# A decoder layer on one core: accumulated sums in the last batch's by-head exponentials, key blocks copied on their own, and a new order of all work

## The diff under test

Four things: in the last batch the eight by-head exponentials of an odd tile write their row sums with `accum_out`, and `xn` on VectorE then skips the sum over that tile; ScalarE waits for the reciprocal of the tile four before, whose sums lie in the same place. The copy of the keys becomes a unit `kb` of its own, which no longer stands behind the transposed values; in the last batch it stands ahead of the norm `ln2`. GpSimd's scaling in `mix` is given a second operation, times 1.0. All orders are new; below are those of the last batch's cross-attention and of `mix` beside it.

```diff
@@ UNITS
...
-    ("kv", 3, (), dict(pe=360, dve=397)),
+    ("kb", 3, (), dict(dve=389)),
+    ("kv", 3, (), dict(pe=350, dve=393)),
...
-    ("ln2", 3, (1,), dict(dve=395, do=396, pool=122)),
+    ("ln2", 3, (1,), dict(dve=400, do=401, pool=121)),
...
-    ("mix", 2, (1,), dict(dve=398, pool=123)),
+    ("mix", 2, (1,), dict(dve=402, pool=125)),
...
-    ("xn", 3, (0, 0), dict(dve=401, pool=124)),
+    ("xn", 3, (0, 0), dict(dve=405, pool=123)),
...
-    ("xn", 3, (3, 1), dict(dve=417, pool=131)),
+    ("xn", 3, (3, 1), dict(dve=421, pool=132)),
...
-    ("xs", 3, (0, 1), dict(act=440, dve=400)),
+    ("xs", 3, (0, 1), dict(act=440, dve=404)),
...
-    ("xs", 3, (2, 1), dict(act=446, dve=407)),
+    ("xs", 3, (2, 1), dict(act=447, dve=411)),
...
-    ("xs", 3, (3, 1), dict(act=454, dve=413)),
+    ("xs", 3, (3, 1), dict(act=454, dve=415)),
...
@@ xs on ScalarE
+                    act.wait_ge(xrec_ready, n - 3)
                     for h in range(8):
                         at = slice(h * L, (h + 1) * L)
-                        ins = act.activation(x_tile(n)[:, at], bank(unit)[:, at], ACT.Exp, bias=xmax[:, n % 4, h:h + 1])
+                        ins = act.activation(x_tile(n)[:, at], bank(unit)[:, at], ACT.Exp, bias=xmax[:, n % 4, h:h + 1],
+                                             accum_out=xsum[:, n % 4, h:h + 1])
...
@@ kv on VectorE
-            def kv(b):
-
-
-                unit = ("kv", b, ())
-                wait_filled(dve, unit)
+            def kb(b):
+
                 if b:
-
                     wait_filled(dve, ("xs", b - 1, (NT - 1, 0)))
                     wait_filled(dve, ("xs", b - 1, (NT - 1, 1)))
                 else:
+                    for gg in range(2):
+                        wait_emptied(dve, ("kf", 0, (gg,)))
                     dve.wait_ge(consts_set, 1)
                 for h in range(4):
                     ins = dve.tensor_scalar(kblk[32 * h:32 * h + 32, :, h % 2, :], kf[32 * h:32 * h + 32, :, b, 0, :],
                                             D ** -0.5, None, ALU.mult)
                 ins.then_inc(kblk_ready, 1)
+
+            def kv(b):
+
+                unit = ("kv", b, ())
+                wait_filled(dve, unit)
...
@@ xn on VectorE
-                link(dve.tensor_reduce(xsum[:, n % 4, :], x_tile(n).rearrange("p (h l) -> p h l", h=8),
-                                       AX_X, ALU.add))
+                if not exp_by_head(n):
+                    link(dve.tensor_reduce(xsum[:, n % 4, :], x_tile(n).rearrange("p (h l) -> p h l", h=8),
+                                           AX_X, ALU.add))
...
@@ mix on GpSimd
-                    ins = pool.tensor_scalar(mix_r[:, c, :], mix_r[:, c, :], mu_sb[:, 0, c:c + 1], None, ALU.mult)
+                    ins = pool.tensor_scalar(mix_r[:, c, :], mix_r[:, c, :], mu_sb[:, 0, c:c + 1], 1.0, ALU.mult, ALU.mult)
```

More of the change, by code:

```diff
@@ new lines @@
+    ("fc", 1, (1,), dict(pe=242, dve=272)),
+    ("fc", 2, (0,), dict(pe=329, dve=368)),
+    ("fc", 2, (1,), dict(pe=344, dve=384)),
+    ("fc", 3, (0,), dict(pe=381, dve=422)),
+    ("fc", 3, (1,), dict(pe=389, dve=428)),
+    ("feat", 0, (), dict(act=21, dve=21)),
+    ("first", 0, (0,), dict(pe=9, act=7, dve=10)),
+    ("first", 0, (1,), dict(pe=10, act=8, dve=11)),
+    ("fk", 0, (0,), dict(pe=160, act=198, pool=51)),
+    ("fk", 0, (1,), dict(pe=192, act=233, pool=62)),
+    ("fk", 1, (0,), dict(pe=258, act=325, pool=89)),
@@ new lines @@
+    ("fk", 1, (1,), dict(pe=288, act=351, pool=100)),
+    ("fk", 2, (0,), dict(pe=358, act=433, pool=122)),
+    ("fk", 2, (1,), dict(pe=368, act=443, pool=129)),
+    ("fk", 3, (0,), dict(pe=391, act=463)),
+    ("fk", 3, (1,), dict(pe=395, act=466)),
+    ("fr", 0, (0,), dict(pe=168, act=212)),
+    ("fr", 0, (1,), dict(pe=206, act=253)),
+    ("fr", 1, (0,), dict(pe=272, act=332)),
+    ("fr", 1, (1,), dict(pe=299, act=365)),
+    ("fr", 2, (0,), dict(pe=361, act=437)),
+    ("fr", 2, (1,), dict(pe=376, act=455)),
@@ new lines @@
+    ("fr", 3, (0,), dict(pe=392, act=465)),
+    ("fr", 3, (1,), dict(act=467)),
+    ("frv", 3, (1,), dict(pe=396)),
+    ("fv", 0, (0,), dict(pe=183, dve=207, sp=37)),
+    ("fv", 0, (1,), dict(pe=217, dve=239, sp=41)),
+    ("fv", 1, (0,), dict(pe=276, dve=307, sp=52)),
+    ("fv", 1, (1,), dict(pe=311, dve=345, sp=54)),
+    ("fv", 2, (0,), dict(pe=366, dve=409, sp=57)),
+    ("fv", 2, (1,), dict(pe=390, dve=432, sp=58)),
+    ("fv", 3, (0,), dict(pe=394, dve=435, sp=59)),
+    ("fv", 3, (1,), dict(dve=436, sp=60)),
@@ L88 @@
+    ("kb", 0, (), dict(dve=82)),
+    ("kb", 1, (), dict(dve=183)),
+    ("kb", 2, (), dict(dve=289)),
+    ("kb", 3, (), dict(dve=389)),
+    ("kf", 0, (0,), dict(pe=46, act=62)),
+    ("kf", 0, (1,), dict(pe=57, act=77)),
+    ("kv", 0, (), dict(pe=71, dve=77)),
+    ("kv", 1, (), dict(pe=182, dve=205)),
+    ("kv", 2, (), dict(pe=259, dve=292)),
+    ("kv", 3, (), dict(pe=350, dve=393)),
     ("ld", 0, (1,), dict(sp=4)),
@@ L143 @@
-    ("load", 0, ("fc",), dict(sp=14)),
+    ("ln1", 1, (1,), dict(dve=37, pool=8)),
+    ("ln1", 2, (0,), dict(dve=61, pool=24)),
+    ("ln1", 2, (1,), dict(dve=86, pool=38)),
+    ("ln1", 3, (0,), dict(dve=256, pool=76)),
+    ("ln1", 3, (1,), dict(dve=262, pool=80)),
+    ("ln2", 0, (0,), dict(dve=98, pool=25)),
+    ("ln2", 0, (1,), dict(dve=106, pool=27)),
+    ("ln2", 1, (0,), dict(dve=196, pool=55)),
+    ("ln2", 1, (1,), dict(dve=204, pool=59)),
+    ("ln2", 2, (0,), dict(dve=305, pool=90)),
@@ new lines @@
+    ("ln2", 2, (1,), dict(dve=314, pool=92)),
+    ("ln2", 3, (0,), dict(dve=397, do=398, pool=120)),
+    ("ln2", 3, (1,), dict(dve=400, do=401, pool=121)),
+    ("ln3", 0, (0,), dict(dve=157, pool=45)),
+    ("ln3", 0, (1,), dict(dve=180, pool=52)),
+    ("ln3", 1, (0,), dict(dve=264, pool=79)),
+    ("ln3", 1, (1,), dict(dve=278, pool=87)),
+    ("ln3", 2, (0,), dict(dve=370, pool=112)),
+    ("ln3", 2, (1,), dict(dve=386, pool=116)),
+    ("ln3", 3, (0,), dict(dve=423, do=424, pool=133)),
+    ("ln3", 3, (1,), dict(dve=430, do=431, pool=134)),
@@ L178 @@
[L178 to L181, removed]
+    ("load", 0, ("rest",), dict(sp=8)),
+    ("load", 0, ("x1",), dict(sp=6)),
+    ("mix", 0, (0,), dict(dve=171, pool=48)),
+    ("mix", 0, (1,), dict(dve=191, pool=56)),
+    ("mix", 1, (0,), dict(dve=282, pool=82)),
+    ("mix", 1, (1,), dict(dve=311, pool=93)),
+    ("mix", 2, (0,), dict(dve=378, pool=117)),
@@ new lines @@
+    ("mix", 2, (1,), dict(dve=402, pool=125)),
+    ("mix", 3, (0,), dict(dve=427)),
+    ("mix", 3, (1,), dict(dve=433)),
+    ("mix_rec", 3, (0,), dict(dve=429)),
+    ("mix_rec", 3, (1,), dict(dve=434)),
+    ("op", 0, (0, 0), dict(pe=54, dve=66)),
+    ("op", 0, (0, 1), dict(pe=58, dve=71)),
+    ("op", 0, (1, 0), dict(pe=88, dve=97)),
+    ("op", 0, (1, 1), dict(pe=92, dve=103)),
+    ("op", 1, (0, 0), dict(pe=133, dve=152)),
+    ("op", 1, (0, 1), dict(pe=141, dve=160)),
+    ("op", 1, (1, 0), dict(pe=174, dve=195)),
@@ new lines @@
+    ("op", 1, (1, 1), dict(pe=175, dve=199)),
+    ("op", 2, (0, 0), dict(pe=230, dve=259)),
+    ("op", 2, (0, 1), dict(pe=241, dve=269)),
+    ("op", 2, (1, 0), dict(pe=271, dve=304)),
+    ("op", 2, (1, 1), dict(pe=279, dve=312)),
+    ("op", 3, (0, 0), dict(pe=323, dve=360)),
+    ("op", 3, (0, 1), dict(pe=331, dve=372)),
+    ("op", 3, (1, 0), dict(pe=354, dve=396)),
+    ("op", 3, (1, 1), dict(pe=356, dve=399)),
+    ("op_last", 3, (1, 0), dict(pe=355)),
+    ("op_last", 3, (1, 1), dict(pe=357)),
@@ L209 @@
-    ("pv", 0, (0, 0), dict(act=155, dve=140)),
-    ("pv", 0, (0, 1), dict(act=158, dve=141)),
+    ("pt", 1, (0, 0), dict(pe=205, act=248)),
+    ("pt", 1, (0, 1), dict(pe=207, act=252)),
+    ("pt", 1, (1, 0), dict(pe=215, act=261)),
+    ("pt", 1, (1, 1), dict(pe=216, act=262)),
+    ("pt", 1, (2, 0), dict(pe=227, act=278)),
+    ("pt", 1, (2, 1), dict(pe=229, act=281)),
+    ("pt", 1, (3, 0), dict(pe=234, act=286)),
+    ("pt", 1, (3, 1), dict(pe=235, act=287)),
+    ("pt", 2, (0, 0), dict(pe=298, act=363)),
@@ new lines @@
+    ("pt", 2, (0, 1), dict(pe=301, act=369)),
+    ("pt", 2, (1, 0), dict(pe=310, act=378)),
+    ("pt", 2, (1, 1), dict(pe=312, act=381)),
+    ("pt", 2, (2, 0), dict(pe=327, act=397)),
+    ("pt", 2, (2, 1), dict(pe=328, act=399)),
+    ("pt", 2, (3, 0), dict(pe=332, act=406)),
+    ("pt", 2, (3, 1), dict(pe=333, act=407)),
+    ("pt", 3, (0, 0), dict(pe=372, act=446)),
+    ("pt", 3, (0, 1), dict(pe=374, act=448)),
+    ("pt", 3, (1, 0), dict(pe=377, act=449)),
+    ("pt", 3, (1, 1), dict(pe=378, act=450)),
@@ new lines @@
+    ("pv", 2, (0,), dict(pe=320)),
+    ("pv", 2, (0, 0), dict(act=391, dve=359)),
+    ("pv", 2, (0, 1), dict(act=393, dve=361)),
+    ("pv", 2, (1,), dict(pe=337)),
+    ("pv", 2, (1, 0), dict(act=412, dve=377)),
+    ("pv", 2, (1, 1), dict(act=414, dve=379)),
+    ("pv", 3, (0,), dict(pe=380)),
+    ("pv", 3, (0, 0), dict(act=452, dve=417)),
+    ("pv", 3, (0, 1), dict(act=453, dve=420)),
+    ("pv", 3, (1,), dict(pe=387)),
```

(96 more changed lines are left out.)

524 lines of the change are left out of this document (163 added, 361 removed).

## The computation

```python
sim = jnp.einsum('bnkh,bmhk->bnhm', q, k)  # self-attention
attn = jax.nn.softmax(sim * scale, axis=1)
o = jnp.einsum('bnhm,bmhv->bnhv', attn, v)
...
v, k, q = (_feature_map(x, fm_w, fm_b) for x in (v, k, q))  # cross-attention: concat(exp(z), exp(-z))
scores = jnp.einsum('nqhd,nkhd->nhqk', q, k) / jnp.sqrt(jnp.float32(EMBED))
attn = jax.nn.softmax(scores, axis=-1)                      # over the 64 context tokens
out = jnp.einsum('nhql,nlhd->nqhd', attn, v)
...
x = x + _L0_attn_ref(_layernorm(x, axis=-1), ...)
x = x + _L0_xattn_ref(ctx_1024, ctx_1024, _layernorm(x, axis=-1), ...)
x = x + _L0_ffn_ref(_layernorm(x, axis=-1), ...)
```

## Baseline

| what | before |
|---|---|
| time, median of 3 runs | 436.59 us (436.24 to 436.9) |
| time of the profiled execution | 436.38 us |
| span of the profiled execution | 434.6 us |
| busy: TensorE, VectorE, ScalarE, GpSimd | 422.4, 364.6, 302.7, 152.8 us |
| 380 to 390 us, busy: TensorE, VectorE, ScalarE, GpSimd | 8.79, 8.04, 3.44, 4.99 us |
| 390 to 400 us, the same | 8.00, 9.63, 6.86, 6.04 us |
| 400 to 410 us, the same | 9.76, 7.83, 6.84, 4.17 us |
| 410 to 420 us, the same | 8.69, 8.03, 4.23, 2.76 us |

### One profiled run, no edit

One profiled execution on the slowest core, in us unless ns is written; L12 is line 12 of the kernel. 1 busy time (PEld: TensorE's weight loads), 2 busy tenths in 40 slices (PEclk: granted clock), 3 DMA queues, 4 the chain that ended last, 5 costly groups with the idle time before them and its releaser, 6 DMA issues.

```text
span 434.6 us, 8203 instructions
## 1 busy us (share of the span) xinstructions
PE 422.4 (97%) x2724; PEld 273.0 (63%) x2724; DVE 364.6 (84%) x666; ACT 302.7 (70%) x766; POOL 152.8 (35%) x199
## 2 busy tenths in 40 slices
PE   7999999999999999999999999999999999888998
PEld 5654463566556764586665775566666765476777
DVE  5788867979999977779999978799989877589775
ACT  3878888687798685656887676667786777338632
POOL 2532114115233334146242531515531233346410
PEclk9999999999999999999999999999999999998999
DMA  7667053545210012600046001440622000000002
GB/s 257 225 203 243 2 181 147 180 143 185 77 48 2 2 49 99 214 29 0 15 157 204 17 2 62 132 145 4 222 93 74 1 2 2 0 2 1 26 2 72
DMA packets 22593, 38.23 MB, mean 88 GB/s; under 512 B 2840, under 2 KB 7704, under 8 KB 22296
## 3 DMA queue, kind: packets, MB, share of 16 engines
q1 hardware_dynamic: 22552, 37.71, 25.8%
HBM read 23.02 MB, written 14.68 MB: 87 GB/s over the span
## 4 chain that ended last, share of the span: by engine, by line
PE 93%; DVE 2%; ACT 2%; POOL 1%; issue 1%; ACTq 0%; DVEq 0%
PE av_bank L934 26%; PE s_pair L920 10%; PE m_bank L865 9%; PE m_bank L869 8%; PE m_bank L994 3%; PE m_bank L1110 3%; PE m_bank L1098 3%; PE m_bank L1188 3%; PE m_bank L1163 2%; PE m_bank L1012 2%; PE av_bank L879 2%; PE m_bank L954 2%; PE m_bank L969 2%; PE m_bank L1127 2%; PE m_bank L1218 2%; PE m_bank L978 2%
## 5 line engine op out<-in xcount | busy, mean ns | idle before, releaser
L1238 ACT ACTIVATE e_sb<-s_pair,nmax 128x512 f32<-128x512 f32 x256 | 174.0, 691 | 62.4 <-DVE nmax L1480 59.5
L1480 DVE TENSOR_REDUCE nmax<-s_pair 128x2 f32<-128x1024 f32 x128 | 153.1, 1214 | 24.7 <-PE s_pair L920 24.1
L934 PE MATMUL av_bank<-e_sb,v_sb 128*64 128x512 f32 x512 | 119.3, 601 | 1.7 <-DVE ot_lo L1492 1.4
L1785 POOL TENSOR_TENSOR v_sb<-v_sb,rsum 128x256 f32<-128x256 f32 x64 | 39.1, 613 | 135.5 <-DVE rsum L1488 134.4
L934 PEld LDWEIGHTS av_bank<-e_sb,v_sb 128*64 128x64 f32 x512 | 32.9, 136 | 62.7 <-issue 55.4
L920 PE MATMUL s_pair<-q_st,k_st 64*128 64x512 f32 x256 | 53.7, 463 | 0.6 <-issue 0.4
L1238 ACT ACTIVATION_READ_ACCUMULATOR e_sb<-s_pair,nmax 128x1 f32 x256 | 53.1, 207 | 0.0
L920 PEld LDWEIGHTS s_pair<-q_st,k_st 64*128 64x128 f32 x256 | 22.3, 184 | 39.9 <-issue 20.1
L1812 POOL TENSOR_TENSOR sx<-sx,xrec 128x512 f32<-128x512 f32 x24 | 24.9, 1043 | 44.4 <-DVE xrec L1669 44.4
L1794 POOL TENSOR_TENSOR rstd<-veps,power 128x2 f32<-128x2 f32 x24 | 16.9, 703 | 46.6 <-DVE veps L1548 46.4
L865 PE MATMUL m_bank<-wo_hi,ot_hi 128*128 128x256 f32 x112 | 31.8, 290 | 0.0
(11 more groups left out here) (209 smaller groups left out, 828.7 us busy)
## 6 DMA issues: line engine op xcount, KB each, us to landing
q_st<-q_parts SPq DMA_DIRECT2D x31, 256.0 KB, 3.9
k_st<-k_parts SPq DMA_DIRECT2D x31, 256.0 KB, 3.7
k_parts<-qkt_hi SPq DMA_DIRECT2D x7, 512.0 KB, 3.1
k_parts<-qkt_lo SPq DMA_DIRECT2D x7, 512.0 KB, 4.1
q_parts<-qkt_hi SPq DMA_DIRECT2D x8, 256.0 KB, 2.0
q_parts<-qkt_lo SPq DMA_DIRECT2D x8, 256.0 KB, 2.3
out<-x_sb SPq DMA_DIRECT2D x7, 256.0 KB, 2.2
x_sb<-in_x SPq DMA_DIRECT2D x3, 512.0 KB, 4.6
```

The costliest lines, as they stand in the source:

```text
L934: mm = pe.matmul(av_bank[n % AV_BANKS][64 * par:64 * par + 64, :], v_sb[:, m, 2 * p + par, :], e_sb[:, (4 * q + 2 * i + par) % E_RING, :], ...
L1238: act.activation(e_sb[:, g % E_RING, :], s_pair[k // 2][:, k % 2, :], ACT.Exp, bias=nmax[:, g % 8:g % 8 + 1], accum_out=esum[:, q % 4, k:k ...
L1480: dve.tensor_reduce(nmax[:, at:at + 2], s_pair[i][:, :, :], AX_X, ALU.max, negate=True)\
L1785: pool.tensor_tensor(v_sb[:, m:m + 2, 2 * p:2 * p + 2, :], v_sb[:, m:m + 2, 2 * p:2 * p + 2, :], rsum[:, q % 4, :].rearrange("p (m h) -> p ...
```

## Forecast, written ahead of the run

TensorE, nearly gapless to 380 us, then the last cross-attention's chain through VectorE, ScalarE and GpSimd (386 to 414 us). Added 13.3 us, less 6.3 slack, 2.1, 0.7 and 0.5, gives 3.7 more: 440.3 us, range 435.5 to 443.5.

## On the chip

The kernel needs nearly the same time, 0.29% less.

| what | before | after |
|---|---|---|
| time, median | 436.41 us (435.65 to 436.9, 6 runs) | 434.56 us (434.38 to 435.58, 6 runs) |
| time and span of the profiled execution | 436.38, 434.6 us | 434.58, 432.8 us |
| busy: TensorE, VectorE, ScalarE, GpSimd | 422.4, 364.6, 302.7, 152.8 us | 420.2, 361.5, 305.8, 147.3 us |
| 390 to 410 us, ScalarE busy | 13.70 us | 17.17 us |

The ratio after to before is 0.9971, with a 95% interval of 0.9961 to 0.9981: faster by 1.85 us.

A forecast was written before the change was run, and what follows sets the result against it.

The forecast's parts named there:

- the accumulator's price: Last cross-attention, ScalarE: 0.42 us more per small exponential, a tile from 1.8 to 5.1 us, 13.3 us over four tiles.
- the other way: Last cross-attention: accumulating costs 0.1 us a head, ScalarE's idle time swallows it, 434.5 us; chance of faster 0.22.
- GpSimd's work behind the first tile: Last cross-attention: work no longer ahead of the first tile on GpSimd helps towards 434.5 us; no size of its own.
- The early copies: Key and value copies leave the chain between 386.63 and 389.65 us: 2.1 of 3.0 us won.
- The missing sum: Last odd tile of the cross-attention: its sum leaves VectorE, 0.7 us won.
- The new orders ahead of 380 us: Up to 380 us TensorE has hardly a gap, so new orders win little: 0.5 us allowed.

## Looking back

### Why the prediction was wrong

It said 440.3 us and slower; the kernel took 434.56 us, faster by 1.85.

**The step that failed: the accumulator's price.** A sum in the accumulator adds a short read behind each exponential. The prediction took the self-attention's exponentials of 512 columns, added the durations of the exponential (691 ns) and of the read (207 ns) as if nothing overlapped, and set these 0.90 us against 0.48 us, which a copy of 512 columns takes from its start to the start of the next instruction. The difference, 0.42 us, it charged to each of the small exponentials by head: 13.3 us for four tiles (32 times 0.42 is 13.4), twice the 6.3 us that ScalarE had idle there. But the two records do overlap, in the trace of the kernel before as well (ScalarE's timeline: start, duration, instruction):

```profile
159.44 0.69 ACT L1238 ACTIVATE e_sb<-s_pair,nmax 128x512 f32<-128x512 f32 x1
160.01 0.21 ACT L1238 ACTIVATION_READ_ACCUMULATOR e_sb<-s_pair,nmax 128x1 f32 x1
160.10 0.70 ACT L1238 ACTIVATE e_sb<-s_pair,nmax 128x512 f32<-128x512 f32 x1
```

The read starts 0.57 us behind the start of its exponential, and the next exponential 0.09 us behind the start of the read: 0.66 us from start to start, not 0.90. An exponential of 512 columns from PSUM with a bias and without a sum (`qf`, 393.27 to 393.84 us before) takes 0.57 us from start to start, so the sum costs 0.09 us there. At 64 columns it is the same: 0.20 us without and 0.29 with the sum. Four tiles cost 3.0 us, and ScalarE was idle for 2.8 us of the 20 between 390 and 410 us even then. A term of 13.3 us was 3.0, under the slack instead of over it.

The prediction named the other way itself: an accumulator at 0.1 us a head, and 434.5 us in all. The price was right. That the time came out so near is in part luck, since of the reasons given for it the earlier keys and the missing sums hold only in part, as the next two paragraphs show, and GpSimd's work behind the first tile was not shown to gain anything: with that work and one feature product moved in the old orders, and with the accumulator, the kernel took 437.46 us.

**The early copies were over-valued.** It counted 2.1 us for key and value copies that leave the chain between 386.6 and 389.7 us. Counted from the last output projection, the first row maximum came only 1.07 us sooner (8.28 us in place of 9.35), as the feed-forward unit `mix`, which stands ahead of it on VectorE, then waited for a product of TensorE that ended at 388.46 us. And the copies now stand on VectorE for 2.44 us ahead of the reciprocal that the last value products of the self-attention wait for. With the copies and the transposition of the values put back, the part behind the projection was longer by 1.77 us, the part ahead of it shorter by 1.52, and the end longer by only 0.25 us. The prediction looked at the place that the copies left, not at the one that they entered.

**The missing sum** was put at 0.7 us, for the last tile. From the first half's value product to that tile's reciprocal it was 5.30 us with the sums put back on VectorE and 4.65 with the accumulator, so the size was about right. With all four sums put back, the median rose by 0.73 us and the end by 0.50. But that is measured in the new orders, and no gain on the kernel before: from the first half's value product to the second half's it took 7.54 us in the old orders, 8.18 in the new ones with the sums on VectorE, and 7.57 with the accumulator, which takes back what the new orders lose there.

**The new orders ahead of 380 us** were allowed 0.5 us. Between two marks at 15 and 355 us both kernels take the same time, 339.40 and 339.35 us, and from there to the last output projection as well, 27.07 and 27.08. With the copies put back this last part took 25.56 us: the orders win 1.5 us there, and the early copies use them up.

**What made the measured outcome.** In the profiled executions nearly all of the gain of 1.91 us has two causes, and both lie between the last output projection and the first half's value product of the last cross-attention. One is that the key and value copies no longer stand ahead of the chain there: its first row maximum comes 1.07 us sooner behind the projection (8.28 us in place of 9.35; with the copies put back in the changed kernel, 9.96). This costs nothing ahead of the projection only because the new orders win as much there. The other is a fall of TensorE's clock that the changed kernel does not have: from the first maximum to that value product it takes 0.81 us less (13.99 us in place of 14.80). The kernel before has a wait of 1.92 us on TensorE at 393.7 us, behind which the granted clock reads 0.50 (1.2 GHz, the lower of its two levels) from 397.0 to about 400.3 us. In a kernel that differed only in the second operation of GpSimd's scaling the wait was the same, the clock stayed up, and the stretch from the first maximum to the value product took 13.71 us, 1.1 us less; the end took 78.54 us in place of 79.73. The changed kernel fills that wait with batch 2's key product, has no wait over 0.82 us behind the last output projection, and does not lose this time; its stretch is 0.28 us longer than the undisturbed one. So against a kernel before whose clock stays up, the profiled changed kernel is ahead by 0.7 us (77.82 against 78.54).

How the parts of the change share in this was read from the same end, one trace each. The new orders without the code took 78.79 us (the time was 1.0013 of that before, interval 0.9999 to 1.0026); with the accumulator and the second operation added 78.07; with the copies moved ahead as well 77.82. In the old orders the accumulator by itself makes the kernel slower (1.0026, interval 1.0014 to 1.0038), since TensorE then waits 0.8 us for the second half's queries, which stand behind the longer heads on ScalarE. Accumulator, copies and second operation together, in the old orders, showed no difference over all runs (0.9996, interval 0.9979 to 1.0013). But the eight of those 12 runs in which the mean granted clock was 1.000 took 435.48 to 435.93 us, 0.7 us less in the median than such runs of the kernel before on the same chip. So it is not shown that the code gains only with the new orders. GpSimd's shorter scaling has no part in the gain: taken back alone in the changed kernel, the time was 434.15 us; added alone to the kernel before, 436.13.

**What stays open.** The mean granted clock was 0.996 or less in 30 of 72 runs of the kernel before and in 1 of 11 of the changed kernel, but the medians of the former's runs with and without that differ by 0.5 us at most, so the fall explains the profiled pair better than the medians. The medians differ by 1.85 us, and 0.7 us of the undisturbed end with at most 0.5 us for the falls leave some 0.6 us. The first 16 us vary by up to 1.5 us from kernel to kernel and from run to run, and may hold that; no run isolated it. Nor was the order of one unit shown to be the cause: no run moved the key product that fills the wait by itself.

### What to carry to other kernels

Take the price of a by-product, such as a sum in the accumulator, from start to start in a timeline and not from the sum of two durations: an exponential of 691 ns with a read of 207 ns took 0.66 us from start to start, and the sum cost 0.09 us at 512 columns as at 64. Work moved ahead has to be charged where it arrives as well as credited where it left; here the two were 1.52 and 1.77 us. And code and order are to be timed together: the accumulator, which lengthened the end by 0.7 us in the old orders (78.54 to 79.20), shortened it by 0.5 in the new (78.32 to 77.82).

### What the runs showed of the hardware

The clock's fall is not decided by the length of the wait alone: behind 1.92 us of idle TensorE the granted clock read 0.50 from 397.0 to about 400.3 us in one execution, behind 1.93 us at the same instruction it stayed at 1.00 in another. Yet most falls are in kernels with a long wait: in the kernel before and the five others whose longest wait on TensorE behind 16 us was 1.9 to 2.3 us the mean granted clock was 0.996 or less in 53 of 125 runs, and in the changed kernel and the three variants of it whose longest was 1.3 to 1.8 us in 2 of 42. The start varies too: the same four `warm` matmuls at 7 us took 1.03 us in the changed kernel and 1.91 us with the new orders alone, by TensorE's timeline, in that order:

```profile
7.22 1.03 PE L883 MATMUL av_bank<-vblk 128*128 128x256 f32 x4
```

```profile
7.49 1.91 PE L883 MATMUL av_bank<-vblk 128*128 128x256 f32 x4
```

The Trainium skill, "TensorE: Matmul & The Clock Gate", section "What's actually happening", says that the gate's observation runs freely and does not begin anew with a kernel, so that the moment at which the clock changes differs from run to run. The pair of waits agrees with that, 1.92 us with a fall and 1.93 without; for the start the runs leave it open, since the granted clock reads 1.00 there in both traces.

A sum in the accumulator cost ScalarE 0.09 us at either size: 0.57 us from start to start without and 0.66 with it at 512 columns, 0.20 and 0.29 us at 64. The read, 0.20 us long in the first rows shown, lies for the most part over its own exponential and the next.

GpSimd's scaling of 128x256 with one operation took 922 ns in the median, and 474 ns when a second operation, times 1.0, was added (one of the twelve still took 913).
